# A sixth place in a one-hot ring, and weights fetched behind the tables: a DLRM tower on one core

## The chip, the cores and the metric

The kernel runs on one core of a Trainium2 chip. The metric is the device time of one execution in microseconds (us), measured from start to end of the program; the time shown for a kernel is the median of several executions. Everything below comes from one execution that was profiled.

The engines of the core run their own instruction streams and meet at semaphores: PE (TensorE, matmuls; its weight loads are listed as PEld), DVE (VectorE), ACT (ScalarE), POOL (GpSimd, which here issues the gathers) and SP (SyncE, which here issues most other DMAs).

## What is computed

For each of 2048 samples 26 rows of 128 floats are looked up in 26 tables; with the sample's dense vector these are 27 vectors. The products of all pairs of them, with the dense vector behind, go through three layers:

```python
e = jnp.stack([tbl_0[ids[:, 0]], ..., tbl_25[ids[:, 25]]], axis=1)
combined = jnp.concatenate([e, r_dense_x[:, None, :]], axis=1)
z = jnp.einsum('bfd,bgd->bfg', combined, combined)[:, _TRIU_I, _TRIU_J]
h = jnp.concatenate([z, r_dense_x], axis=1)
h = jnp.maximum(h @ W_top1 + b_top1, 0.0)     # 479 -> 512
h = jnp.maximum(h @ W_top2 + b_top2, 0.0)     # 512 -> 256
y = h @ W_top3                                # 256 -> 1
```

## The kernel before

**Chunks and rounds.** The samples are worked in 8 chunks of two tiles of 128 (NCOL = 256 columns). Ten tables of at most 1024 rows are held in SBUF, split into a high and a low part (`table_hi`, `table_lo`, float32r), and looked up by matmul; the rows of the other 16 fields are gathered from memory by indirect DMAs of POOL (L351), 32 for a chunk, into two buffers. A round takes the front of one chunk, the layers of the chunk before and the first look-ups of the next.

**Look-ups and the ring.** A look-up takes two tables at once; there are five a chunk, each of four steps. For each step DVE compares the chunk's ids with two row numbers (L542) and writes a one-hot tile of 128x1024 elements; PE multiplies it with both table parts in eight matmuls (L377). The one-hot tiles lie in a ring of `RING` = 5 places: one-hot n may be written when PE has used one-hot n - 5. ACT copies the result of a look-up into `vecs` (L617). The gathered rows get there by PE transposes into `tr_ps` (L388) and a copy by ACT; the two banks of `tr_ps` are used in turn.

**Pairs and layers.** Gram products (L402: 64 small matmuls of 26 vectors each, eight groups a chunk, four for each tile, called r = 0 to 3) go into the one bank `gram_ps`, and ACT copies each group into `work` before PE may start the next. Behind the four groups of a tile DVE does 26 transposes of 32 rows and one copy (L559, L554, "samples"), which lay the pairs out in columns; PE transposes them in three units (L420, "pairs"), ACT copies the high part, and DVE subtracts it to get the low part (L512, `pairs_lo`). Layer 1 (L424 to L426) takes three matmuls for each product (high by high, low by high, high by low); its first matmul waits until the banks of `tower_ps` are free, which the third `pairs_lo` subtraction tells. Layers 2 and 3 follow.

**The order of work** is written out by hand in lists of steps (`FIRST`, `ROUND`, `LAST`), which every engine walks, doing those steps that it has a part in. `look_up(p, h)` is half a look-up on PE, and for DVE the making of the two one-hots that lie five steps further on. A round begins with the gathered rows of tile 0, `both(2)` (the third look-up; DVE makes four one-hots), the second unit of rows, the first two pair units, `both(3)`, the third pair unit, `both(4)`, then layer 1 in four parts with the gram groups of tile 0 between; then the rows of tile 1 with layer 2 and the samples of tile 0; then the first two look-ups of the next chunk with the gram groups of tile 1 between, layer 3, and the samples of tile 1. In the first round there are no layers: `FILL` splits the ten tables (ACT copies the high part, DVE subtracts) and makes the first look-ups as the tables come.

**The weights** (six parts: four of W_top1 with its bias, two of W_top2, of 192 or 256 KB) are also split into high and low. Before, ACT fetches each part (L633) into one of the two halves of `raw_w`, which held every fourth raw table before that; ACT copies the high part and DVE subtracts (`w_lo`, L512). The fetch of parts 0 and 1 waits until eight tables are split; the fetch of parts 2 and 3 waits for the `w_lo` splits of 0 and 1, that of 4 and 5 for those of 2 and 3. ACT walks the list in order, so what stands behind such a fetch waits with it. The last fetch is followed by two small loads. SP walks its own list: tables, then for each chunk the next index tiles, the next lookup ids (`ids_bc`, L269) and the next dense vectors.

Of the kernel before, what the change touches and what calls it, by code (L numbers as in the profile page):

```python
# [35 lines left out]
KD = 2  # L36
DS = KT // KD
RING = 5
PAIRS = FIELDS * VECS // 2

# [19 lines left out]
def dlrm_tower(nc, x_cols, ids, lookup_ids, tables, lookup_tables, w1, w2, b2, w3, y):  # L60
# [12 lines left out]
    with ExitStack() as ctx:  # L73
        def sb(name, shape, dt=F32):
            return ctx.enter_context(nc.sbuf_tensor(name, shape, dt))
# [33 lines left out]
        dense_hi = sb("dense_hi", [P, NCOL], F32R)  # L109
        dense_lo = sb("dense_lo", [P, NCOL], F32R)  # L110
        hid1_hi = sb("hid1_hi", [P, M1, NCOL], F32R)
        hid1_lo = sb("hid1_lo", [P, M1, NCOL], F32R)
        w1_hi = sb("w1_hi", [P, N_P + 1, H1], F32R)
# [17 lines left out]
        raw_split = sem("raw_split")  # L131
        raw_w_loaded = [sem(f"raw_w_loaded{b}") for b in range(2)]
        raw_w_hi = sem("raw_w_hi")
# [40 lines left out]
        def of(chunk, stage, *counts):  # L174
# [5 lines left out]
        grams_of = lambda s, r: of(0, "gram", [s], [r])  # L180
        samples_of = lambda chunk, s: of(chunk, "samples", [s], range(COPIED))
        onehots = lambda first, last: [(n // (LP * DS), "onehots", n // DS % LP, n % DS) for n in range(first, last)]
        look_up = lambda p, h, chunk=0: (of(chunk, "lookup", [p], [h]) + onehots(
            chunk * NEXT + DS * p + DS // 2 * h + RING, chunk * NEXT + DS * p + DS // 2 * (h + 1) + RING))
        looked_up = lambda p, chunk=0: of(chunk, "looked up", [p])
        both = lambda p: look_up(p, 0) + look_up(p, 1) + looked_up(p)
        NEXT = LP * DS
        pairs, layer1s = of(-1, "pairs", range(N_P)), of(-1, "layer1", range(M1))
# [5 lines left out]
        ROWS = between(rows_of(1, 0) + layer2s[:1] + rows_of(1, 1) + layer2s[1:] + rows_of(1, 2), samples_of(0, 0))  # L194
        AHEAD = []
        for r in range(GR):
            AHEAD += look_up(r // 2, r % 2, 1)


            AHEAD += of(1, "first tile looked up", [r // 2]) if r % 2 else []  # L200
            AHEAD += (of(1, "second tile looked up", [0]) if r == GR - 1 else []) + grams_of(1, r)
        AHEAD += layer3s + of(1, "second tile looked up", [1]) + of(0, "dense parts")
        ROUND = START + ROWS + AHEAD + samples_of(0, 1)

        split = lambda first, last: of(0, "split", range(first, last))
        fetch = lambda *n: of(0, "fetch", n)
# [14 lines left out]
        for r in range(GR):  # L221
# [10 lines left out]
                if chunk == ahead and at[0] in ("looked up", "rows")] == [  # L232
# [13 lines left out]

        WEIGHTS = [(raw_w[0:size, c % 2, :], w1_hi[0:size, c, :], w1_lo[0:size, c, :], w1[at:at + size, :])
                   for c, (at, size) in enumerate(zip(w1_at, w1_sizes))]
# [17 lines left out]
        def _(sp):  # L266
# [96 lines left out]
        def _(pe):  # L363
            pe.wait_ge(ident_ready, 1)

            def look_up(i, p, h, first=False):
                n = TR_USE["looked up", p]
                if h == 0:
                    pe.wait_ge(tr_evac, TRS * i + n + 1)
                if h == 0 and first:  # L370
                    pe.wait_ge(raw_split, 2 * p + 2)
                for d in range(DS // 2 * h, DS // 2 * (h + 1)):
                    step = p * DS + d
                    pe.wait_ge(onehot_made, LP * DS * i + step + 1)
                    for k, t, part in product(range(KD), range(2), (table_hi, table_lo)):
                        first_k, last_k = d == 0 and k == 0, d == DS - 1 and k == KD - 1
                        last = nc.tensor.matmul(tr_ps[n % 2][:, t, 0:NCOL], part[:, 2 * p + t, d * KD + k, :],  # L377
                                                onehot[:, step % RING, k, t, :],
                                                start=first_k and part is table_hi, stop=last_k and part is table_lo)
                    last.then_inc(onehot_used if d < DS - 1 else tr_ready, 1)  # L380
# [129 lines left out]
        def _(dve):  # L510
# [13 lines left out]
            def make_onehots(i, p, d, first):  # L524
                step = p * DS + d
                if p == 0 and d == 0:
                    dve.wait_ge(*((ids_bc_first, 16) if first else (ids_bc_loaded[0], 16 * (i + 1))))
                if p == 1 and d == 0 and first:
                    dve.wait_ge(ids_bc_loaded[0], 16)
                if p == 3 and d == 0:  # L530
                    dve.wait_ge(ids_bc_loaded[1], 16 * (i + 1))

                if step >= RING:
                    used_i, used = i, step - RING
                else:
                    used_i, used = i - 1, step - RING + LP * DS
                if step >= RING or not first:
# [4 lines left out]
                nc.vector.tensor_tensor(  # L542
                    onehot[:, step % RING].rearrange("p k t n -> p k (t n)"),
                    ids_bc[:, 2 * p:2 * p + 2, :].rearrange("p t n -> p (t n)").unsqueeze(1).to_broadcast(
                        [P, KD, 2 * NCOL]),
                    row_no[:, d * KD:(d + 1) * KD].unsqueeze(2).to_broadcast([P, KD, 2 * NCOL]),
                    ALU.is_equal).then_inc(onehot_made, 1)
# [24 lines left out]
            def split_layer1(i, m, bank=None):  # L572
# [5 lines left out]

            stages = {"split": split_table, "weights": split_weights, "samples": samples,
                      "dense parts": split_dense, "pairs": split_pairs, "layer1": split_layer1,  # L580
                      "layer1 sum": lambda i, m: split_layer1(i, m, tr_ps[m // 2][:, m % 2])}

            def take_round(i, chunks, first=False, steps=ROUND):
                for chunk, stage, *at in steps:
                    if chunk in chunks:
                        if stage == "onehots":
# [28 lines left out]
        def _(act):  # L615
# [9 lines left out]

            def fetch_weights(i, n):
                raw_part, _, _, src = WEIGHTS[n]
                if n < 2:

                    act.wait_ge(raw_split, (NL - RAWS) // RAWS * RAWS + RAWS)  # L630
                else:
                    act.wait_ge(raw_w_split, n - 1)
                act.dma_start(raw_part, src).then_inc(raw_w_loaded[n % 2], 16)  # L633
                if n == len(WEIGHTS) - 1:
                    act.dma_start(w3_sb[:], w3).then_inc(weights_loaded, 16)
                    act.dma_start(b2_sb[:], b2).then_inc(weights_loaded, 16)

            def split_weights(i, n):
                act.wait_ge(raw_w_loaded[n % 2], 16 * (n // 2 + 1))
                whole, hi, _, _ = WEIGHTS[n]  # L640
                copy(hi, whole).then_inc(raw_w_hi, 1)
# [57 lines left out]
            def evac_layer3(i, s):  # L699
                if s == TILES_PER_CHUNK - 1:  # L700
# [3 lines left out]

            stages = {"split": split_table, "fetch": fetch_weights, "weights": split_weights, "looked up": evac_lookup, "rows": evac_rows,
                      "first tile looked up": lambda i, p: evac_tile_lookup(i, p, 0),
# [74 lines left out]
```

## Time and profile before

| | us |
|---|---|
| median of 3 runs (lowest, highest) | 373.73 (372.96, 375.18) |
| the profiled execution | 377.3 |
| its span, first to last instruction | 374.8 |
| PE busy | 342.5 (91%) |
| DVE busy | 278.3 (74%) |
| POOL busy | 247.9 (66%) |
| ACT busy | 151.3 (40%) |

The profiled execution took 2.5 us more than its span. Times in the rows further down count from the start of the span. A matmul's end is modelled and matmuls overlap, so that a busy PE need not run at its peak; a stretch of matmuls is better measured from start to start. The granted clock (PEclk) is a share of TensorE's full 2.4 GHz.

### The profile page before, as it was taken

Reading aid. Unit: us, or ns where it says so; the run is one execution under the profiler, and the core shown is the slowest. Engines: PE = TensorE matmul, PEld = TensorE weight load, DVE = VectorE, ACT = ScalarE, POOL = GpSimd, SP = SyncE. Lnnn points to the kernel's source line nnn. Section 1 sums busy time; section 2 is a strip of 40 time slices with the busy share of each in tenths; the row PEclk is TensorE's granted clock in tenths of the full one; section 3 lists DMA queues with packets and bytes.
Section 4 is the critical chain, followed back from the end, with each engine's and each line's share of the span. In section 5 each row is a group of like instructions: output and inputs, shape, how many; then the busy total and the mean of one; then the engine's idle time right before and its main releaser. Section 6 shows DMA issues by size and latency. Waiting matters only on the chain.

```text
span 374.8 us, 14248 instructions
## 1 busy us (share of the span) xinstructions
PE 342.5 (91%) x6320; PEld 319.1 (85%) x6320; DVE 278.3 (74%) x676; ACT 151.3 (40%) x271; POOL 247.9 (66%) x263
## 2 busy tenths in 40 slices
PE   0887977899999999999999999999999999999877
PEld 0776866889999899988999899988999899998776
DVE  4999958895679947895779948894779848863321
ACT  3454242623445252533444252523444252625312
POOL 5877777777777777777777777777777777700000
PEclk9989898999999999999999999999999999999968
DMA  6965334332224322432223322432223322200000
GB/s 223 324 219 142 99 105 107 99 69 71 54 54 115 79 61 53 115 70 68 54 59 107 88 52 60 109 85 54 58 55 114 81 59 54 70 11 3 4 0 3
DMA packets 17117, 30.97 MB, mean 83 GB/s; under 512 B 7488, under 2 KB 9152, under 8 KB 17056
## 3 DMA queue, kind: packets, MB, share of 16 engines
q0 software_dynamic: 8192, 16.79, 17.8%
q1 hardware_dynamic: 7488, 11.76, 10.5%
q10 hardware_dynamic: 1376, 1.51, 1.3%
q8 instruction: 50, 0.82, 0.9%
q14 instruction: 11, 0.09, 0.1%
HBM read 30.03 MB, written 0.01 MB: 80 GB/s over the span
## 4 chain that ended last, share of the span: by engine, by line
PE 83%; DVE 9%; ACT 3%; DMA 2%; issue 2%; ACTq 0%; SPq 0%
PE tr_ps L377 39%; PE gram_ps L402 13%; PE tower_ps L424 7%; PE tr_ps L388 7%; PE tower_ps L425 6%; PE tower_ps L426 6%; DVE onehot L542 4%; DVE work L559 3%; PE tower_ps L486 2%; PE tower_ps L420 2%; DMA work<-in_lookup_tbl 2%; DVE table_lo L512 2%; ACT work L617 1%; DVE w_lo L512 1%; PE tr_ps L424 1%
## 5 line engine op out<-in xcount | busy, mean ns | idle before, releaser
L351 POOL DMA_INDIRECT rows<-in_tbl,idx x256 | 247.1, 965 | 79.6 <-issue 76.5
L542 DVE TENSOR_TENSOR onehot<-ids_bc,row_no 128x1024 fp32r<-128x1024 int16 x160 | 185.6, 1214 | 23.1 <-PE tr_ps L377 19.6
L377 PE MATMUL tr_ps<-onehot,table_hi 128*128 128x256 f32 x640 | 167.7, 299 | 15.2 <-DVE table_lo L512 13.4
L377 PE MATMUL tr_ps<-onehot,table_lo 128*128 128x256 f32 x640 | 158.9, 286 | 0.0
L377 PEld LDWEIGHTS tr_ps<-onehot,table_hi 128*128 128x128 f32 x640 | 124.5, 195 | 21.0 <-issue 13.6
L377 PEld LDWEIGHTS tr_ps<-onehot,table_lo 128*128 128x128 f32 x640 | 125.0, 195 | 0.0
L617 ACT ACTIVATE vecs<-tr_ps 128x512 f32<-128x512 f32 (+2 forms) x94 | 72.4, 772 | 103.0 <-PE tr_ps L377 92.8
L402 PE MATMUL gram_ps<-vecs 128*26 128x26 f32 x4096 | 55.7, 191 | 8.0 <-ACT work L617 6.0
L402 PEld LDWEIGHTS gram_ps<-vecs 128*26 128x26 f32 x4096 | 45.1, 103 | 20.8 <-ACT work L617 7.4
L559 DVE STREAM_TRANSPOSE work<-work 128x32 f32<-128x32 f32 x416 | 52.5, 192 | 13.9 <-ACT work L617 13.9
L617 ACT ACTIVATE work<-gram_ps 128x208 f32<-128x208 f32 x64 | 34.5, 540 | 61.9 <-PE gram_ps L402 57.3
L388 PE MATMUL tr_ps<-ident,rows 128*128 128x128 f32 x256 | 35.0, 275 | 2.0 <-ACT vecs L617 1.8
L576 DVE SCALAR_TENSOR_TENSOR hid_lo<-tower_ps,hid_hi 128x256 fp32r<-128x256 f32 x28 | 11.3, 419 | 32.4 <-ACT hid_hi L620 20.0
L388 PEld LDWEIGHTS tr_ps<-ident,rows 128*128 128x128 f32 x256 | 28.5, 141 | 2.8 <-issue 2.1
L424 PE MATMUL tower_ps<-pairs_hi,w_hi 128*128 128x256 f32 (+1 forms) x84 | 23.7, 282 | 0.0
L425 PE MATMUL tower_ps<-pairs_lo,w_hi 128*128 128x256 f32 (+1 forms) x84 | 23.7, 282 | 0.0
L426 PE MATMUL tower_ps<-pairs_hi,w_lo 128*128 128x256 f32 (+1 forms) x84 | 23.6, 281 | 0.0
L620 ACT ACTIVATE hid_hi<-tower_ps 128x256 fp32r<-128x256 f32 x28 | 10.8, 384 | 27.4 <-PE tower_ps L426 27.4
L424 PE MATMUL tower_ps<-hid_hi,w_hi 128*128 128x256 f32 x64 | 19.2, 300 | 0.0
L425 PE MATMUL tower_ps<-hid_lo,w_hi 128*128 128x256 f32 x64 | 18.1, 283 | 0.0
L426 PE MATMUL tower_ps<-hid_hi,w_lo 128*128 128x256 f32 x64 | 18.1, 283 | 0.0
L426 PEld LDWEIGHTS tower_ps<-pairs_hi,w_lo 128*128 128x128 f32 (+1 forms) x84 | 16.0, 191 | 0.0
(55 smaller groups left out, 250.2 us busy)
## 6 DMA issues: line engine op xcount, KB each, us to landing
work<-in_lookup_tbl SPq DMA_DIRECT2D x8, 512.0 KB, 5.9
rows<-in_tbl,idx POOLq DMA_INDIRECT x256, 2.6
ids_bc<-in_lookup_ids SPq DMA_DIRECT2D x7, 384.0 KB, 4.2
ids_bc<-in_lookup_ids SPq DMA_DIRECT2D x9, 256.0 KB, 7.6
raw_w<-in_lookup_tbl SPq DMA_DIRECT2D x2, 512.0 KB, 6.6
dense_next<-in_x_cols SPq DMA_DIRECT2D x8, 128.0 KB
raw_w<-in_w_rows ACTq DMA_DIRECT2D x3, 256.0 KB
raw_w<-in_W_top ACTq DMA_DIRECT2D x2, 256.0 KB
```

Of the source, the lines that this page charges most:

```text
L351: pool.indirect_dma_start(out=rows[s][:, f, :], out_offset=None, in_=tables[IN_SLOT[f]][:, :], in_offset=bass.IndirectOffsetOnAxis(ap=idx[ ...
L377: last = nc.tensor.matmul(tr_ps[n % 2][:, t, 0:NCOL], part[:, 2 * p + t, d * KD + k, :], onehot[:, step % RING, k, t, :], start=first_k an ...
L388: last = nc.tensor.transpose(out[:, k, :], rows[s][:, f, :], ident[:])
L402: last = nc.tensor.matmul(out[j * SLOT:j * SLOT + FIELDS, k, :], vecs[:, sample, 0:FIELDS], vecs[:, sample, 1:VECS], start=True, stop=True)
L424: nc.tensor.matmul(out, w_hi, x_hi, start=first, stop=False)
L425: nc.tensor.matmul(out, w_hi, x_lo, start=False, stop=False)
L426: return nc.tensor.matmul(out, w_lo, x_hi, start=False, stop=last)
L512: return nc.vector.tensor_tensor(lo, whole, hi.bitcast(F32), ALU.subtract)
L542: nc.vector.tensor_tensor(onehot[:, step % RING].rearrange("p k t n -> p k (t n)"), ids_bc[:, 2 * p:2 * p + 2, :].rearrange("p t n -> p (t ...
L559: made = nc.vector.transpose(inter[:, s, at:at + SLOT], gram[:, f - 1, s, :])
L576: nc.vector.scalar_tensor_tensor(hid1_lo[:, m, :], src, 0.0, hid1_hi[:, m, :].bitcast(F32), ALU.max, ALU.subtract).then_inc(tower_evac[n % ...
L617: return nc.scalar.activation(out, src, ACT.Copy)
```

## The change

Three things are done at once.

- The ring gets a sixth place, `onehot_later`, in the memory of `raw_w`, which is free once all weights are split. One-hots up to number 32 still go into five places. Number 33 (counted over all chunks) is the first in the new place: it is made at the end of the first round, behind a wait for all six weight splits. From there on one-hot n waits for the use of n - 6, and each step of a round makes the one-hots six steps further on.
- All six weight parts are fetched by SP, behind the tables in its queue: parts 0 to 3 at once into memory in which the results of layer 1 (`hid1_hi`, `hid1_lo`) will lie later, parts 4 and 5 into `raw_w` behind the wait for eight table splits; the two small loads follow. ACT fetches nothing, and each part has a semaphore of its own.
- The high copies of all six parts on ACT stand between the fourth and the fifth look-up of the first chunk; the six subtractions on DVE stand behind the last gram group of tile 0, ahead of its samples. Before, the parts were split in pairs at three places: behind the second gram group of tile 0, behind its samples, and behind the last gram group of tile 1.

```diff
 RING = 5
+LATER_RING = RING + 1
...
-        raw_w = sb("raw_w", [P, 2, H1])
+        with nc.sbuf_tensor("raw_w", [P, 2, H1], F32) as raw_w:
+            pass
+
+        onehot_later = sb("onehot_later", [P, KD, 2, NCOL], F32R)
...
+        with nc.sbuf_tensor("raw_w1_0", [P, 2, H1], F32) as raw_w1_0:
+            pass
         hid1_hi = sb("hid1_hi", [P, M1, NCOL], F32R)
+        with nc.sbuf_tensor("raw_w1_1", [P, 2, H1], F32) as raw_w1_1:
+            pass
         hid1_lo = sb("hid1_lo", [P, M1, NCOL], F32R)
...
         FILL = (onehots(0, 2) + split(0, 2) + onehots(2, RING) + split(2, 4)
-                + both(0) + split(4, 6) + of(0, "dense vector") + of(0, "dense parts") + both(1) + rows_of(0, 0)
-                + split(6, 8) + both(2) + rows_of(0, 1) + split(8, 10) + fetch(0, 1) + both(3) + both(4))
-        weights = lambda n: of(0, "weights", [n])
-        FIRST = (FILL + rows_of(1, 0) + grams_of(0, 0) + grams_of(0, 1) + weights(0) + weights(1) + fetch(2, 3)
-                 + rows_of(1, 1) + grams_of(0, 2) + grams_of(0, 3) + samples_of(0, 0) + rows_of(1, 2)
-                 + weights(2) + weights(3) + fetch(4, 5)
-                 + [step for step in AHEAD if step[0] >= 0 and step[1] != "dense parts"]
-                 + weights(4) + weights(5) + samples_of(0, 1))
+                + both(0, RING) + split(4, 6) + of(0, "dense vector") + of(0, "dense parts") + both(1, RING) + rows_of(0, 0)
+                + split(6, 8) + both(2, RING) + rows_of(0, 1) + split(8, 10) + both(3, RING)
+                + of(0, "weights hi", range(N_P + 3)) + both(4, RING))
+        first_ahead = [step for step in ahead(RING) if step[0] >= 0 and step[1] != "dense parts"]
+        FIRST = (FILL + rows_of(1, 0) + grams_of(0, 0) + grams_of(0, 1) + rows_of(1, 1) + grams_of(0, 2)
+                 + grams_of(0, 3) + of(0, "weights lo", range(N_P + 3)) + samples_of(0, 0) + rows_of(1, 2)
+                 + first_ahead + samples_of(0, 1))
+
+
+        FIRST_STEPS = NEXT + 2 * DS + RING
+        FIRST += onehots(FIRST_STEPS, FIRST_STEPS + 1)
...
+            for n, (raw_part, _, _, src) in enumerate(WEIGHTS):
+                if n == N_P + 1:
+
+                    sp.wait_ge(raw_split, (NL - RAWS) // RAWS * RAWS + RAWS)
+                sp.dma_start(raw_part, src).then_inc(raw_w_loaded[n], 16)
+            sp.dma_start(w3_sb[:], w3).then_inc(weights_loaded, 16)
+            sp.dma_start(b2_sb[:], b2).then_inc(weights_loaded, 16)
             load_next_idx(0, 0)
...
+                count = LP * DS * i + step
+                before = count - (RING if count < FIRST_STEPS else LATER_RING)
+                if count == FIRST_STEPS:
+                    dve.wait_ge(raw_w_split, len(WEIGHTS))
+                elif before >= 0:
+                    used_i, used = before // (LP * DS), before % (LP * DS)
```

## Rows read from the trace of the kernel before

**Rows 1.** Busy time by stage, cut at the first layer 1 matmul of rounds; second number: length

```profile
44.00:68.70 24.70, 17.63 (x593) 16.08 (x593) 17.63 (x42) 10.01 (x20) 18.91 (x20) 0.93 0.36 96
...
83.83:125.74 41.91, 41.52 (x790) 38.93 (x791) 32.62 (x83) 16.96 (x33) 31.63 (x34) 1.00 0.30 75
...
293.48:334.84 41.36, 41.32 (x790) 38.80 (x791) 31.50 (x81) 17.06 (x32) 26.48 (x28) 1.00 0.23 56
```

Behind the length stand PE, PEld, DVE, ACT and POOL busy with their instructions, then PEclk, the DMA share and GB/s.

**Rows 2.** DVE in order of time, one round: start, duration, line, operation, idle before

```profile
195.65 0.42 DVE L512 TENSOR_TENSOR dense_lo<-dense_next,dense_hi 128x256 fp32r<-128x256 f32 x1 [1.33 <-ACT dense_hi L617]
...
199.38 4.61 DVE L542 TENSOR_TENSOR onehot<-ids_bc,row_no 128x1024 fp32r<-128x1024 int16 x4
...
204.57 4.60 DVE L542 TENSOR_TENSOR onehot<-ids_bc,row_no 128x1024 fp32r<-128x1024 int16 x4
209.10 0.41 DVE L512 TENSOR_TENSOR pairs_lo<-tower_ps,pairs_hi 95x256 fp32r<-95x256 f32 x1
```

**Rows 3.** PE in order of time: instructions behind idle time, in the fill and a round

```profile
23.48 0.35 PE L377 MATMUL tr_ps<-onehot,table_hi 128*128 128x256 f32 x1 [1.37 <-ACT vecs L617]
...
59.08 0.95 PE L402 MATMUL gram_ps<-vecs 128*26 128x26 f32 x64 [2.41 <-ACT work L617]
...
67.88 1.06 PE L388 MATMUL tr_ps<-ident,rows 128*128 128x128 f32 x8 [1.00 <-ACT vecs L617]
...
209.61 0.35 PE L424 MATMUL tower_ps<-dense_hi,w_hi 128*128 128x256 f32 x1 [0.32 <-issue]
```

**Rows 4.** The chain that ended last, same round: start, duration, what

```profile
200.99 3.74 PE tr_ps L377 x32
...
204.95 4.35 PE tr_ps L377 x32
```

**Rows 5.** ACT and its DMA issues (ACTq) in order of time, in the fill

```profile
30.54 0.86 ACTq L633 DMA_DIRECT2D raw_w<-in_w_rows  x2
...
43.15 1.98 ACT L617 ACTIVATE vecs<-tr_ps 128x512 f32<-128x512 f32 x2 [7.15 <-PE tr_ps L377]
...
47.23 1.14 ACT L617 ACTIVATE w_hi<-raw_w 128x512 fp32r<-128x512 f32 x2
...
49.64 0.66 ACT L617 ACTIVATE vecs<-tr_ps 128x512 f32<-128x512 f32 x1 [1.28 <-DVE w_lo L512]
...
58.51 0.53 ACT L617 ACTIVATE work<-gram_ps 128x208 f32<-128x208 f32 x1 [4.66 <-issue]
```

**Rows 6.** DVE in order of time, in the fill

```profile
37.22 9.13 DVE L542 TENSOR_TENSOR onehot<-ids_bc,row_no 128x1024 fp32r<-128x1024 int16 x8
...
55.77 1.28 DVE L512 TENSOR_TENSOR w_lo<-raw_w,w_hi 96x512 fp32r<-96x512 f32 x2
...
68.89 1.29 DVE L512 TENSOR_TENSOR w_lo<-raw_w,w_hi 128x512 fp32r<-128x512 f32 x2 [1.23 <-ACT w_hi L617]
70.11 3.27 DVE L559 STREAM_TRANSPOSE work<-work 128x32 f32<-128x32 f32 x26
```

**Rows 7.** DMA issues of the page: operation, count, KB each, median us to landing

```profile
work<-in_lookup_tbl SPq DMA_DIRECT2D x8, 512.0 KB, 5.9
```

**Rows 8.** DMA issues of SP in order of time, with the waits between

```profile
29.61 11.44 SPq L269 DMA_DIRECT2D ids_bc<-in_lookup_ids  x2
```

**Rows 9.** POOL's gathers in order of time

```profile
56.55 1.32 POOL L351 DMA_INDIRECT rows<-in_tbl,idx  x1 [0.30 <-issue]
...
66.94 0.94 POOL L351 DMA_INDIRECT rows<-in_tbl,idx  x1 [0.30 <-issue]
```

**Rows 10.** The gathers' tile: from the start of a gather to landing

```profile
DMA to landing us min/median/max: 2.5/2.6/4.3
```

**Rows 11.** DVE in the last round: the second group of one-hots

```profile
330.27 3.47 DVE L542 TENSOR_TENSOR onehot<-ids_bc,row_no 128x1024 fp32r<-128x1024 int16 x3
```

**Rows 12.** Busy time in two stretches of look-ups, columns as in rows 1

```profile
24.90:28.30 3.40, 3.40 (x16) 3.40 (x17) 3.40 (x4) 0.22 (x1) 2.77 (x3) 0.53 0.71 239
...
68.70:72.50 3.80, 3.80 (x35) 3.80 (x34) 3.60 (x22) 1.68 (x3) 2.89 (x4) 1.00 0.46 114
```

More of the change, by code:

```diff
@@ L131, in dlrm_tower @@
         raw_split = sem("raw_split")
-        raw_w_loaded = [sem(f"raw_w_loaded{b}") for b in range(2)]
+        raw_w_loaded = [sem(f"raw_w_loaded{n}") for n in range(N_P + 3)]
         raw_w_hi = sem("raw_w_hi")
@@ L181, in dlrm_tower @@
         samples_of = lambda chunk, s: of(chunk, "samples", [s], range(COPIED))
+        NEXT = LP * DS
         onehots = lambda first, last: [(n // (LP * DS), "onehots", n // DS % LP, n % DS) for n in range(first, last)]
[L183 to L184 removed]
+        look_up = lambda p, h, chunk=0, ring=LATER_RING: (of(chunk, "lookup", [p], [h]) + onehots(
+            chunk * NEXT + DS * p + DS // 2 * h + ring, chunk * NEXT + DS * p + DS // 2 * (h + 1) + ring))
         looked_up = lambda p, chunk=0: of(chunk, "looked up", [p])
[L186 to L187 removed]
+        both = lambda p, ring=LATER_RING: look_up(p, 0, 0, ring) + look_up(p, 1, 0, ring) + looked_up(p)
         pairs, layer1s = of(-1, "pairs", range(N_P)), of(-1, "layer1", range(M1))
@@ L194, in dlrm_tower, with ahead @@
         ROWS = between(rows_of(1, 0) + layer2s[:1] + rows_of(1, 1) + layer2s[1:] + rows_of(1, 2), samples_of(0, 0))
[L195 to L203, printed above, removed]
+        def ahead(ring):
+            steps = []
+            for r in range(GR):
+                steps += look_up(r // 2, r % 2, 1, ring)
+                steps += of(1, "first tile looked up", [r // 2]) if r % 2 else []
+                steps += (of(1, "second tile looked up", [0]) if r == GR - 1 else []) + grams_of(1, r)
+            return steps + layer3s + of(1, "second tile looked up", [1]) + of(0, "dense parts")
@@ L217, in dlrm_tower, with place @@
+        FIRST_STEPS = NEXT + 2 * DS + RING
+        FIRST += onehots(FIRST_STEPS, FIRST_STEPS + 1)
+        def place(count):
+            while count > FIRST_STEPS:
+                count -= LATER_RING
+            if count == FIRST_STEPS:
+                return onehot_later[:]
+            return onehot[:, count % RING]
         own = lambda steps: [(chunk + 1, *step) for chunk, *step in steps]
@@ L377, in look_up @@
                         last = nc.tensor.matmul(tr_ps[n % 2][:, t, 0:NCOL], part[:, 2 * p + t, d * KD + k, :],
-                                                onehot[:, step % RING, k, t, :],
+                                                place(LP * DS * i + step)[:, k, t, :],
                                                 start=first_k and part is table_hi, stop=last_k and part is table_lo)
@@ L531, in make_onehots @@
                     dve.wait_ge(ids_bc_loaded[1], 16 * (i + 1))
[L533 to L537, printed above, removed]
+                count = LP * DS * i + step
+                before = count - (RING if count < FIRST_STEPS else LATER_RING)
+                if count == FIRST_STEPS:
+                    dve.wait_ge(raw_w_split, len(WEIGHTS))
+                elif before >= 0:
+                    used_i, used = before // (LP * DS), before % (LP * DS)
                     if used % DS == DS - 1:
@@ L542, in make_onehots @@
                 nc.vector.tensor_tensor(
-                    onehot[:, step % RING].rearrange("p k t n -> p k (t n)"),
+                    place(count).rearrange("p k t n -> p k (t n)"),
                     ids_bc[:, 2 * p:2 * p + 2, :].rearrange("p t n -> p (t n)").unsqueeze(1).to_broadcast(
@@ L577, in split_layer1 @@
                                                ALU.max, ALU.subtract).then_inc(tower_evac[n % 2], 1)
-            stages = {"split": split_table, "weights": split_weights, "samples": samples,
+            stages = {"split": split_table, "weights lo": split_weights, "samples": samples,
                       "dense parts": split_dense, "pairs": split_pairs, "layer1": split_layer1,
@@ L585, in take_round @@
                     if chunk in chunks:
-                        if stage == "onehots":
+                        if stage == "onehots" and i + chunk < CHUNKS:
                             make_onehots(i + chunk, *at, first and chunk == 0)
@@ L624, in split_table @@
                 copy(table_hi[:, n].rearrange("p k d -> p (k d)"), raw[n % RAWS]).then_inc(raw_hi, 1)
[L626 to L636, printed above, removed]
             def split_weights(i, n):
-                act.wait_ge(raw_w_loaded[n % 2], 16 * (n // 2 + 1))
+                act.wait_ge(raw_w_loaded[n], 16)
                 whole, hi, _, _ = WEIGHTS[n]
@@ L703, in evac_layer3 @@
                          tower_ps[AT_3 % 2][:, 0:TILES_PER_CHUNK]).then_inc(tower_evac[AT_3 % 2], 1)
-            stages = {"split": split_table, "fetch": fetch_weights, "weights": split_weights, "looked up": evac_lookup, "rows": evac_rows,
+            stages = {"split": split_table, "weights hi": split_weights, "looked up": evac_lookup, "rows": evac_rows,
                       "first tile looked up": lambda i, p: evac_tile_lookup(i, p, 0),
```

5 lines of the change are left out of this document (3 added, 2 removed).

## The prediction

> **What bounds the kernel now.** I read the time by stages first, cutting the span where PE starts layer 1 of a round [rows 1]. From 83.83 to 293.48 five rounds follow each other, 41.93 us each in the mean (the first stands in the rows); PE is busy for all but 0.4 us of it at a granted clock of 1.00, and DVE for 32.6 us. The sixth, which reaches into the last round, takes 41.36, with PE busy for 41.32. Ahead of them, from 44 to 68.7, PE is busy for only 17.63 of 24.70 us. So there are two questions: what sets the length of a round, and who leaves PE idle before the first one.
>
> **A round.** The list of waits charges PE with next to nothing there, so I read DVE in time [rows 2]. From 195.65 it has no gap: a dense split, 26 transposes, four one-hots, two pair splits, four one-hots, and the third pair split, which ends at 209.10 + 0.41 = 209.51. PE's first layer 1 matmul starts at 209.61 [rows 3], 0.10 us behind it; the other four rounds show the same 0.10. So layer 1 waits for that split, and DVE sets the round from the last gram evacuation to layer 1. The chain of waits shows what else is late there [rows 4]: the 32 matmuls of the fourth look-up take 3.74 us, those of the fifth 4.35. Four one-hots take DVE 4.60 us, a pitch of 1.13, while PE uses one in 0.94: three steps of the fifth look-up each wait some 0.2 us for a one-hot that has just been made. This 0.6 us is what a sixth place can cure.
>
> **The fill.** Here the engines hand delays to each other. ACT [rows 5] stands in front of a fetch until DVE has split the weights that lie in the buffer: its evacuation at 49.64 comes 1.28 us late because of that, and the gram evacuation at 58.51 comes 4.66 us late, behind the split pair of DVE at 55.77 [rows 6] and the last fetch instructions. PE then waits 2.41 us for that evacuation at 59.08 [rows 3]. The last pair of splits, at 68.89, itself waiting 1.23 us, pushes the sample transposes to 70.11 [rows 6].
>
> **The change, part by part.**
> Up to 46.35 (37.22 + 9.13 [rows 6]) DVE's order stays as it is. *Hi copies*: a pair took 1.14 us [rows 5], so six take 3.4; they go to ACT's idle 7.15 us before 43.15 and cost nothing, if the last part has landed by 39.7. *Fetches*: they leave ACT and go onto SP's queue behind the tables. The last two wait for the same table split as the first two did before, and those were issued at 30.54, two in 0.86 us [rows 5]. So SP has issued them and the two small ones by about 32.4; a table twice their size landed in 5.9 us [rows 7], which puts them at 38 or sooner. Nothing waits. Queued behind them on SP are the next lookup ids, issued at 29.61 before [rows 8] and now near 33. With 5.9 us to landing they are there at 39; the fourth of the eight one-hots, from about 40.6, needs them. A late landing would make DVE wait, between 0 and 1 us; I take 0. The next index load, also behind them, has until 40: 32 gathers at 0.94 + 0.30 us [rows 9] go before its own.
>
> *Lo splits*: six in a row on DVE from 46.35, three pairs of 1.28 less overlap, until 50.1. ACT no longer copies or waits between the gram evacuations. From 47.4 two links follow (a product of about 1.0 us, an evacuation of 0.53, hand-overs: 1.63 each), and the fourth evacuation ends at 50.7. So DVE, free at 50.1, starts the first sample transposes at 50.7 and is through at 54.1. PE does two look-up steps and a gram product in turn, 1.87 and 0.95 us from 50.2 on, without the 2.41 us gap: the chunk's last product starts at 60.5, and with the half look-up that ACT takes first its evacuation ends at 62.5. DVE's eight one-hots, 8 x 1.13 from 54.1, are made at 63.1, and their places are free by then. The second sample transposes then start at 63.1 instead of 70.11.
>
> From there DVE alone needs 3.4 (samples), 1.13 for one one-hot more (the new place is first filled here; it adds to this one chain), 4.6, 0.66, 4.53 and 0.41: layer 1 could start at 77.9 instead of 83.83, 5.9 us earlier.
>
> *What is late next*: the gathers. POOL runs at its own pace, and the last gather for the second transpose unit of that round starts at 66.94 [rows 9]. A gather lands 2.6 us after its start, 2.5 to 4.3 [rows 10], here at 69.5; PE, with transposes and four look-up steps behind that evacuation, would be ready at 67.0. From those transposes PE needs 0.87, pair transposes 0.45, the fourth look-up 3.74, 0.22 and the fifth about 3.9: layer 1 at 78.7. The third pair split is through by then, so I take 78.8 and a gain of **5.0 us**. The ends are 5.9 (gathers in time) and 3.3 (landing 4.3 us after the start).
>
> Do the six splits hold up the gathers? The gather of 56.55 took 1.32 us instead of 0.94 [rows 9]; it had met the second split of 55.77, and ended 0.82 after it. So a gather was held to the end of the split that it met. On six splits two gathers would lose some 0.3 each, about what the gathers beside the first four lost before: 0. The Trainium skill (GPSIMD Engine Reference, Specifications) says that GpSimd's SBUF interfaces are shared with VectorE, with contention where a DVE instruction has two SBUF inputs, as these splits have; the 0.38 us agree. If that held a gather over the whole run of six, the sum would be 2.6 us instead of 5.6.
>
> *The rounds*: the sixth place lets the one-hots of steps 18 and 19 be made in the earlier group, so the fifth look-up goes at 0.94 a step. But between the two groups and the third pair split DVE has four and four one-hots as before, only each one further on. The split still ends at the same time, and layer 1 waits for it: PE's 0.6 us becomes 0.6 us more of waiting behind the look-up. I take **0**. Upper end: if layer 1 did not depend on that split, PE would gain 0.6 + 0.32 us a round, 4.6 in five.
>
> *The last round*: there the second group is three one-hots, from 330.27 for 3.47 us [rows 11], the third split of 0.41 follows, and PE starts layer 1 at 334.84 [rows 1], some 0.7 us behind it. Here PE is the bound, and the 0.6 us count: **0.6**; between 0 and 0.7.
>
> **Sum.** 5.0 + 0 + 0.6 = 5.6 us. The profiled execution took 377.3 (span 374.8), 3.6 above the median of the three runs; it would come to 371.7. Taken off the median, 373.73 becomes 368.1, 1.5% less. About 0.5% (1.87 us) can be told from no change.
>
> **Rivals.**
> *The place pays in every round* (layer 1 follows the look-up, not the split): 368.1 - 4.6 = 363.5. Against it stands the same 0.10 us in five rounds; for it only that 0.6 us of stretch are there. 0.08.
> *The gathers are held over the whole run of splits*: they land some 3 us later, layer 1 at 81.8, gain 2.6, time 371.1. For it: the held gather. Against: it was let in at the end of one split. 0.10.
> *The weights' traffic reaches the tables or the lookup ids*: six parts of up to 256 KB, 1.5 MB, share the DMA engines with the last two tables and the gathers. DVE has no slack up to 46.35, so what it waits there shifts its path from 77.9 on; at 4 us the gain is 2, at 6 us nothing: 373. For it, DMA traffic was dense in the fill; against, the parts stand behind the tables in the same queue. 0.07.
> *The clock*, the one on the slower side: PE's idle time before layer 1 grows from 0.32 to about 0.95 us in each round. After an idle 1.37 us at 23.48 the matmuls of 24.90 to 28.30 ran at a granted 0.53, close to the lower of the two levels (1.2 GHz); after an idle 1.00 at 67.88 those of 68.70 to 72.50 ran at 1.00, 2.4 GHz [rows 3, 12]. The new gap lies nearer to the second. A drop costs what those 16 matmuls took above the 0.117 us that one takes at full clock (3.74 / 32): 3.40 - 1.87 = 1.53 us. The time is more than 0.5% above before from five drops on; with one in each of six rounds the time is 368.1 + 9.2 = 377.3. 0.05. The Trainium skill (TensorE: Matmul & The Clock Gate, A second HAM failure mode) reports a kernel whose short idle times between groups of matmuls made the clock swing between its two levels; by that the time would be this 377. The rounds before, with 0.32 us idle and a clock of 1.00, don't show it.
>
> **How the numbers follow.** The forecast has 0.70: its own ends are gains of 3.8 and 6.6 (3.3 or 5.9 and the last round), 369.9 and 367.1. Below lies the place that pays, above the held gathers. The range 365.0 to 372.0 takes in the held gathers, the scatter of a median and a part of the way to 363.5; outside are most of the place that pays, the traffic and the clock, under 0.2. Faster by over 0.5% (below 371.9): the forecast, the place and most of the held gathers, 0.85. Within 0.5%: the rest of those and the traffic, 0.10. Slower: the clock, 0.05.
>
> **What would show it.** Right: no ACT wait for a weight split between 47 and 60; six splits on DVE at 46 to 50; the second sample transposes near 63; layer 1 of the first round near 78.8 behind a transpose unit that waited for gathers; rounds of 41.9 as before, layer 1 still 0.10 behind the third pair split, with an idle PE of 0.9 us before it; the fifth look-up in 3.8 us. Wrong: rounds shorter than 41.5 (then the split was not what layer 1 waited for); a clock under 1.00 behind layer 1's gap; DVE waiting for ids or tables before 46; gathers that take over 2 us beside the splits.

## The result, and the profile after

The changed kernel took 370.83 us (median; 369.4 to 371.98) beside 374.46 for the kernel before: a ratio of 0.9889 [0.9855, 0.9924], 1.1% less. A second measurement, on another occasion, gave 371.79 beside 374.39, 0.9930 [0.9905, 0.9956]. The forecast was 368.1 with a range of 365.0 to 372.0; so the sign and the range held, and 5.6 us of gain became 3.6 and 2.6.

The profiled execution took 369.4 (span 367.2). Its busy time by stage, with the columns of [rows 1], cut again where layer 1 starts:

```profile
44.00:68.70 24.70, 19.81 (x561) 18.10 (x561) 24.51 (x74) 9.03 (x16) 18.61 (x21) 1.00 0.23 57
77.72:119.80 42.08, 40.96 (x792) 38.67 (x791) 32.54 (x83) 17.87 (x33) 31.78 (x34) 1.00 0.29 74
287.75:328.59 40.84, 40.76 (x791) 38.75 (x792) 30.36 (x80) 16.24 (x31) 29.78 (x32) 1.00 0.23 59
328.59:367.20 38.61, 31.25 (x696) 28.22 (x694) 11.70 (x66) 13.98 (x30) 0.00 (x0) 0.96 0.01 3
```

The same view of the kernel before, behind the last of its layer 1 starts:

```profile
334.84:374.80 39.96, 32.73 (x696) 29.62 (x694) 11.69 (x66) 14.02 (x30) 0.00 (x0) 0.90 0.01 3
```

Against [rows 1], layer 1 of the first round comes 6.11 us earlier (77.72 for 83.83). The five rounds take 42.01 in the mean, 0.38 more in all; the round that reaches into the last one takes 40.84 for 41.36, 0.52 less. The remaining 1.35 us of the two spans (39.96 to 38.61) lie in the tail, which the change does not touch: the granted clock there was 0.90 before and 0.96 now. Spans of single executions therefore tell the stages, and the medians tell the sum: the profiled 377.3 of the kernel before lies above its four other executions, and 369.4 is the lowest of the four after.

The fill on DVE, in order of time:

```profile
34.89 2.35 DVE L541 TENSOR_TENSOR table_lo<-work,table_hi 128x1024 fp32r<-128x1024 f32 x2
...
46.21 3.73 DVE L541 TENSOR_TENSOR w_lo<-raw_w,w_hi 128x512 fp32r<-128x512 f32 x6
50.06 3.27 DVE L589 STREAM_TRANSPOSE work<-work 128x32 f32<-128x32 f32 x26
...
62.51 3.27 DVE L589 STREAM_TRANSPOSE work<-work 128x32 f32<-128x32 f32 x26
...
76.92 0.41 DVE L541 TENSOR_TENSOR pairs_lo<-tower_ps,pairs_hi 95x256 fp32r<-95x256 f32 x1
```

No line has idle time ahead of it (it would stand in brackets). The six splits stand in a row where DVE used to wait, as it did before by these two lines, and the second sample transposes start at 62.51 (before 70.11 [rows 6]).

```profile
47.89 1.29 DVE L512 TENSOR_TENSOR w_lo<-raw_w,w_hi 128x512 fp32r<-128x512 f32 x2 [1.53 <-ACT w_hi L617]
52.36 3.28 DVE L559 STREAM_TRANSPOSE work<-work 128x32 f32<-128x32 f32 x26 [3.18 <-ACT work L617]
```

The chain that ended last shows what set layer 1 here:

```profile
66.10 2.50 DMA rows<-in_tbl,idx
...
68.65 1.09 PE tr_ps L417 x8
69.74 0.44 PE tower_ps L449 x4
70.17 3.74 PE tr_ps L406 x32
73.92 0.22 PE tower_ps L449 x2
74.14 3.74 PE tr_ps L406 x32
77.88 0.12 PE tower_ps L453
```

It is the last gather, then PE without a gap: the link that was forecast as late next. DVE's third pair split was through at 77.33 (76.92 + 0.41), 0.39 us ahead of layer 1.

### The profile page after: what moved, and what is told of

The parts are those of the page before. It is cut to its first block, busy times and chain, and to the rows that moved or that the text cites. A ratio compares the mean times of both kernels' runs of the same rounds, so it can differ in the third digit from the quotient of the medians.

```text
span 367.2 us, 14248 instructions
## 1 busy us (share of the span) xinstructions
PE 332.1 (90%) x6320; PEld 312.0 (85%) x6320; DVE 278.0 (76%) x676; ACT 151.5 (41%) x271; POOL 246.6 (67%) x263
## 4 chain that ended last, share of the span: by engine, by line
PE 79%; POOL 9%; issue 5%; DMA 3%; DVE 1%; ACT 1%; POOLq 0%
PE tr_ps L406 36%; PE gram_ps L431 12%; POOL rows L380 9%; PE tower_ps L453 7%; PE tr_ps L417 7%; PE tower_ps L454 6%; PE tower_ps L455 6%; DMA rows<-in_tbl,idx 2%; PE tower_ps L515 2%; PE tower_ps L449 2%; DVE work L589 1%; PE tr_ps L453 1%; PE tr_ps L454 1%; PE tr_ps L455 1%; DMA idx<-in_ids 0%
## 5 line engine op out<-in xcount | busy, mean ns | idle before, releaser
L572 DVE TENSOR_TENSOR onehot<-ids_bc,row_no 128x1024 fp32r<-128x1024 int16 x138 | 160.9, 1213 | 22.1 <-PE tr_ps L406 18.7
L406 PE MATMUL tr_ps<-onehot,table_hi 128*128 128x256 f32 x552 | 140.0, 292 | 13.9 <-DVE table_lo L541 11.1
L406 PE MATMUL tr_ps<-onehot,table_lo 128*128 128x256 f32 x552 | 134.1, 282 | 0.0
L406 PEld LDWEIGHTS tr_ps<-onehot,table_hi 128*128 128x128 f32 x552 | 105.1, 190 | 16.2 <-issue 11.1
L406 PEld LDWEIGHTS tr_ps<-onehot,table_lo 128*128 128x128 f32 x552 | 105.5, 191 | 0.0
L572 DVE TENSOR_TENSOR onehot_later<-ids_bc,row_no 128x1024 fp32r<-128x1024 int16 x22 | 26.7, 1212 | 0.0
L406 PE MATMUL tr_ps<-onehot_later,table_lo 128*128 128x256 f32 x88 | 21.6, 279 | 0.0
L406 PE MATMUL tr_ps<-onehot_later,table_hi 128*128 128x256 f32 x88 | 21.6, 279 | 0.0
```

Source lines behind the costliest of these rows:

```text
L572: nc.vector.tensor_tensor(place(count).rearrange("p k t n -> p k (t n)"), ids_bc[:, 2 * p:2 * p + 2, :].rearrange("p t n -> p (t n)").unsq ...
```

## Experiments

All ratios are to the kernel before on the same chip, with 95% intervals.

**1. The changed kernel again, and with five places.** The second kernel keeps the weights' new way and gives the ring its old five places in all rounds:

```diff
-LATER_RING = RING + 1
+LATER_RING = RING
...
```

> The changed kernel once more, to narrow its interval. Forecast on record: 1.5% under before; its first four runs gave 0.989. Either theory (the sixth place pays nothing in the middle rounds, or it pays) expects 0.985 to 0.992 here; rounds from layer 1 to layer 1 of 41.7 to 42.15 us, as in its first profile.

> The changed kernel with five places all the way: no one-hot goes into the new memory, the weights stay moved. Theory (layer 1 waits for the third pair split, which comes behind the same eight one-hots with five places or six): rounds of 41.9 us as before, the fifth look-up back at 4.35 us and PE's idle time before layer 1 back at 0.3 us; only the last round gives back 0.5 us, so the time is 0 to 1 us above that of the changed kernel. Rival (the place pays in each round): 0.6 to 0.9 us more in each of five rounds, 3 to 5 us above it.

Measured: 371.79, 0.9930 [0.9905, 0.9956], and with five places 371.11, 0.9902 [0.9867, 0.9937]. The first lies just above the 0.985 to 0.992 that was expected. The second was expected 0 to 1 us above the first and came out 0.7 below, within the intervals; the 3 to 5 us of the rival are not there. So the sixth place pays nothing that can be measured. The chain shows why; first a round of the changed kernel, then one with five places:

```profile
198.87 3.74 PE tr_ps L406 x32
202.61 0.93 issue
203.54 0.36 PE tower_ps L453
```

```profile
198.16 4.40 PE tr_ps L401 x32
202.56 0.31 issue
202.87 0.35 PE tower_ps L448
```

The fifth look-up is 0.66 shorter and the idle time behind it 0.62 longer. Layer 1 starts 0.10 us behind the end of the third pair split, here as there (203.44 to 203.54 and 202.77 to 202.87). On DVE the places only change which one-hot is made in the same stretch; first the round of the changed kernel, then the split with five places:

```profile
198.50 1.21 DVE L572 TENSOR_TENSOR onehot<-ids_bc,row_no 128x1024 fp32r<-128x1024 int16 x1
199.63 1.21 DVE L572 TENSOR_TENSOR onehot_later<-ids_bc,row_no 128x1024 fp32r<-128x1024 int16 x1
200.76 2.34 DVE L572 TENSOR_TENSOR onehot<-ids_bc,row_no 128x1024 fp32r<-128x1024 int16 x2
203.03 0.41 DVE L541 TENSOR_TENSOR pairs_lo<-tower_ps,pairs_hi 95x256 fp32r<-95x256 f32 x1
```

```profile
202.36 0.41 DVE L536 TENSOR_TENSOR pairs_lo<-tower_ps,pairs_hi 95x256 fp32r<-95x256 f32 x1
```

**2. The place alone.** The kernel before with the sixth place; weights fetched and split as before.

```diff
+LATER_RING = RING + 1
...
+onehot_later = sb("onehot_later", [P, KD, 2, NCOL], F32R)
...
+FIRST += onehots(FIRST_STEPS, FIRST_STEPS + 1)
```

> The kernel before with the sixth place alone; the weights are fetched and split as before. Theory: the place pays nothing in a round, the first round pays 1.1 us of DVE for one one-hot more, the last round gains 0.5: 0 to +1 us against the kernel before, ratio 0.999 to 1.004, rounds of 41.9, the fifth look-up in 3.7 to 3.8 us and PE idle for 0.9 to 1.0 us before layer 1. Rival (the place pays 0.6 to 0.9 us in each round): 370 to 371, ratio 0.988 to 0.991.

Measured: 375.81, 1.0006 [0.9973, 1.0039]. The rounds take 41.89 in the mean. The one-hot more costs the first round what was expected: from DVE's last table split to layer 1 it takes 49.96 us for 48.88; the round that reaches into the last one is 0.74 shorter. PE waits behind the look-up as in the changed kernel:

```profile
211.03 0.36 PE L438 MATMUL tower_ps<-dense_hi,w_hi 128*128 128x256 f32 x1 [0.97 <-issue]
```

**3. The third pair split earlier.** If layer 1 waits for that split and not for the look-up, the split has to move ahead of one-hots that nobody needs yet. Here it stands behind two of the four one-hots of the second group; three one-hots of the next chunk go between the layer 1 parts.

```diff
-                 + both(3) + pairs[2:] + both(4))
+                 + of(0, "lookup", [3], [0]) + onehots(AT_3RD, AT_3RD + 2) + of(0, "lookup", [3], [1]) + looked_up(3)
+                 + pairs[2:] + onehots(AT_3RD + 2, AT_3RD + 5) + of(0, "lookup", [4], range(2)) + looked_up(4))
...
-            START += layer1s[r:r + 1] + grams_of(0, r)
+            START += layer1s[r:r + 1] + onehots(AT_3RD + 5 + r, AT_3RD + 6 + r)[:GR - 1 - r] + grams_of(0, r)
```

> The changed kernel, six places, with the third pair split moved on DVE in front of two of the four one-hots of its group, and the four one-hots of the next group spread between the layer 1 splits. Theory (the split is what layer 1 waits for): the idle 0.95 us before layer 1 goes, rounds of 40.9 to 41.2 us, 4.5 to 6 us less than the changed kernel, ratio to before near 0.973. Rival (something else of DVE or the gathers sets the round just behind the split): rounds stay at 41.6 to 42.1 and the time falls by less than 2 us.

> The same earlier split with five places. Theory: the one-hot of the last step of the fifth look-up now stands behind the split, so that PE gets it 1.1 us before the split used to end and needs 1.0 us for that step: rounds of 41.7 to 42.0, 0 to 1 us less than with five places and the old order; the place and the earlier split pay only together. Rival (the earlier split pays alone, the place is not needed): rounds near 41.1 as with six places.

Measured: with six places 363.6, 0.9717 [0.9682, 0.9751]; with five 368.9, 0.9855 [0.9829, 0.9881]. With six, one round of PE and DVE:

```profile
160.48:201.24 40.76, 40.66 (x793) 38.66 (x791) 32.82 (x83) 17.10 (x32) 30.71 (x34) 1.00 0.27 76
```

```profile
198.46 1.21 DVE L574 TENSOR_TENSOR onehot_later<-ids_bc,row_no 128x1024 fp32r<-128x1024 int16 x1
199.59 0.41 DVE L543 TENSOR_TENSOR pairs_lo<-tower_ps,pairs_hi 95x256 fp32r<-95x256 f32 x1
199.92 3.47 DVE L574 TENSOR_TENSOR onehot<-ids_bc,row_no 128x1024 fp32r<-128x1024 int16 x3
```

The split is through at 200.00, 1.24 us ahead of layer 1 at 201.24, and PE is busy for all but 0.10 us of the round: PE is the bound, and the rounds take 40.80 in the mean for 42.01. With five places the fifth look-up's last one-hot is made behind the split, and the chain returns to DVE:

```profile
200.73 0.33 DVE pairs_lo L538
201.07 1.14 DVE onehot L567
202.25 1.20 PE tr_ps L403 x8
```

So the place is worth 5.3 us (368.9 to 363.6) once layer 1 no longer waits for the split, and nothing before. The version with six places beats both kernels. With five places the early split took 2.2 us off the old order (371.11 to 368.9) where 0 to 1 was expected; the rounds, 41.71 for 41.76 in the mean, do not show it, and its cause stays open.

**4. What took the rest of the gain.** In the second measurement's profile layer 1 of the first round stood at 79.37, in the first at 77.72. The two differ at 31 to 37 us. PE in the first profile, and then in the second, at the transposes of the second unit of tile 0 of the first chunk, whose last gather had started at 24.77 and 24.85:

```profile
31.32 1.09 PE L417 MATMUL tr_ps<-ident,rows 128*128 128x128 f32 x8 [3.01 <-DMA rows<-in_tbl,idx]
```

```profile
32.83 1.97 PE L417 MATMUL tr_ps<-ident,rows 128*128 128x128 f32 x8 [4.44 <-DMA rows<-in_tbl,idx]
```

Before, they stood at 29.37 with no wait:

```profile
29.37 1.03 PE L388 MATMUL tr_ps<-ident,rows 128*128 128x128 f32 x8
```

ACT takes the evacuation of that unit ahead of the copies of tables 8 and 9, and DVE waits for those (second profile, ACT and DVE):

```profile
34.84 1.11 ACT L647 ACTIVATE vecs<-tr_ps 128x1024 f32<-128x1024 f32 x1 [5.61 <-PE tr_ps L417]
35.83 1.99 ACT L647 ACTIVATE table_hi<-work 128x1024 fp32r<-128x1024 f32 x2
```

```profile
36.91 2.36 DVE L541 TENSOR_TENSOR table_lo<-work,table_hi 128x1024 fp32r<-128x1024 f32 x2 [1.86 <-ACT table_hi L647]
```

From 28 to 32 the DMA engines were busy for 0.43 of the time before, for 0.85 in the first profile and 0.96 in the second. Two kernels tell the causes apart. One holds back the fetch of all six parts, not only of the last two, until eight tables are split; the other leaves the fetches and alters ACT's order:

```diff
-                if n == N_P + 1:
+                if n == 0:
                     sp.wait_ge(raw_split, (NL - RAWS) // RAWS * RAWS + RAWS)
```

```diff
-                + split(6, 8) + both(2, RING) + rows_of(0, 1) + split(8, 10) + both(3, RING)
+                + split(6, 8) + both(2, RING) + split(8, 10) + rows_of(0, 1) + both(3, RING)
```

> The changed kernel with the fetch of all six weight parts held back until the eighth table is split (near 30.5 us in the trace), not only that of the last two. Theory (the parts' traffic holds back the gathers of tile 0's second unit, their evacuation stands in front of ACT's last two table copies, and DVE waits for those): PE's transposes of that unit come at 29.4 to 30 as in the kernel before, ACT's copy of table 8 near 31.5, DVE's split of it at 34.9 with no wait, the weights' high copies still in ACT's idle time before 43, layer 1 of the first round at 77.5 to 78 in the trace; the time is 0 to 2 us below that of the changed kernel, a ratio of 0.986 to 0.991 to the kernel before. Rival (the wait comes from something else, such as the tables themselves): PE still waits 3 us or more near 30 and the time is that of the changed kernel. Second rival (parts fetched later land too late): DVE or ACT waits for a part behind 43, and the time is longer.

> The changed kernel with ACT's order altered alone: the copies of tables 8 and 9 stand ahead of the evacuation of tile 0's second transpose unit. Theory: PE still waits 3 to 4.5 us for the late gathers near 31, but DVE's split of table 8 starts at 34.9 whatever the gathers do; the weights' low parts end near 50 and layer 1 of the first round comes at 77.5 to 78; the time is 0 to 2 us below the changed kernel's, ratio 0.986 to 0.991. Rival (PE's own lateness decides, not DVE's wait for the tables): layer 1 stays at 78 to 79.5 and the time is the changed kernel's.

Measured: the later fetch 369.62, 0.9849 [0.9811, 0.9886]; the altered order 370.45, 0.9859 [0.9820, 0.9898]; for both 0.986 to 0.991 was expected. The later fetch, DMA share (the number ahead of the last) and PE:

```profile
28.00:32.00 4.00, 3.79 (x29) 3.57 (x27) 4.00 (x5) 1.96 (x3) 3.24 (x3) 0.87 0.23 59
```

```profile
29.77 1.04 PE L416 MATMUL tr_ps<-ident,rows 128*128 128x128 f32 x8
```

The wait is gone, and DVE's table split comes on time: layer 1 follows it by 42.84 us (35.36 to 78.20), as in the first profile (34.89 to 77.72, 42.83); before it took 48.88 (34.95 to 83.83). Here DVE's third pair split, through at 77.98, was last and not PE, which ended its look-up at 77.29; so near are the two chains. All six executions lie between 369.1 and 370.7, the fifteen of the changed kernel between 369.4 and 373.5. The other two kernels with the later fetch (experiments 5 and 6) don't wait there either, with these transposes at 29.27 and 28.61. Of the seven profiles with the early fetch all wait, six of them for 3.01 to 4.91 us. So the parts' traffic is what held the gathers. The seventh, of the first kernel in experiment 5, waits only 0.97 and has the transposes at 29.64; why it was spared stays open.

With the altered order the trace went against the theory:

```profile
33.57 1.97 PE L417 MATMUL tr_ps<-ident,rows 128*128 128x128 f32 x8 [4.91 <-DMA rows<-in_tbl,idx]
```

```profile
35.24 2.35 DVE L541 TENSOR_TENSOR table_lo<-work,table_hi 128x1024 fp32r<-128x1024 f32 x2
...
52.88 3.27 DVE L589 STREAM_TRANSPOSE work<-work 128x32 f32<-128x32 f32 x26 [2.05 <-ACT work L647]
```

```profile
32.00:36.00 4.00, 2.43 (x12) 2.43 (x13) 4.00 (x4) 0.42 (x1) 3.05 (x4) 0.59 0.87 247
36.00:40.00 4.00, 4.00 (x22) 4.00 (x22) 3.73 (x4) 0.68 (x1) 3.17 (x3) 0.55 0.43 119
```

DVE no longer waits for the tables, but PE is 4.2 us late (33.57 for 29.37) and behind that idle time worked at a granted 0.59 and 0.55 until 40; the fourth gram evacuation comes late and DVE waits for it. Layer 1 stood at 80.46. So in this trace PE's lateness, with the lower clock behind it, cost time without any wait for tables, as the rival had it. A smaller lateness cost none: with the transposes at 31.32 in the first profile and 31.64 in the kernel with five places, layer 1 came at 77.72 and 77.74. The two medians' intervals overlap, so whether the altered order helps at all stays open.

**5. The two repairs with the early split.**

> Six places with the third pair split two one-hots earlier, and ACT's copies of tables 8 and 9 ahead of the late evacuation. Theory: the two repairs act in different stages and add: rounds of 40.8 as with the early split, layer 1 of the first round near 77.5, 1 to 2 us below the early split alone (363.6), 361.5 to 363, a ratio of 0.965 to 0.971. Rival (the gathers of the next rounds or PE itself are the bound already): the same as the early split alone, 363 to 364.

> The early third pair split with six places, and all six weight parts fetched behind the eighth table split. Theory: the two act in different stages (rounds, fill) and add: PE's transposes of tile 0's second unit near 30 and no DVE wait at 35, layer 1 of the first round at 77.5 to 78.5, rounds of 40.8; 361 to 362.5 us against 363.6 for the early split alone, a ratio of 0.963 to 0.968. Rival (with the split early, PE and the gathers set the first layer 1, so the fill gains nothing more): 363 to 364.5, 0.970 to 0.973, as when the tables were put first.

Measured: with the altered order 364.62, 0.9719 [0.9681, 0.9757]; with the later fetch 364.29, 0.9719 [0.9687, 0.9751]; the early split alone had 0.9717. Neither adds anything that can be measured, so both theories, by which a repair takes off 1 to 2.6 us more, missed, and the times are those of the rivals. The trace with the altered order says little on its repair, since its gathers were hardly held (29.64); layer 1 of the first round came at 78.32. In the trace with the later fetch layer 1 of the first round came at 77.78, 1.16 earlier than with the early split alone (78.94), and its chain there was again the gather and PE:

```profile
66.10 2.56 DMA rows<-in_tbl,idx
...
68.71 1.09 PE tr_ps L419 x8
```

But its tail, from the last layer 1 start, took 39.22 at a clock of 0.93, that of the early split alone 38.62 at 0.96. So a gain of 1.2 us is seen in one stage of one execution and not in the medians; which it is stays open.

**6. The splits' place.** The later fetch, with DVE's weight splits back in three pairs:

```diff
...
-                 + grams_of(0, 3) + of(0, "weights lo", range(N_P + 3)) + samples_of(0, 0) + rows_of(1, 2)
-                 + first_ahead + samples_of(0, 1))
+                 + grams_of(0, 3) + samples_of(0, 0) + of(0, "weights lo", range(2, 4)) + rows_of(1, 2)
+                 + first_ahead + of(0, "weights lo", range(4, 6)) + samples_of(0, 1))
```

(the first pair goes behind the second gram group)

> All six parts fetched behind the eighth table split, but DVE's low copies of the weights in three pairs at their old places (behind the second gram product, behind the first sample transposes, ahead of the second ones) instead of six in a row. Theory (DVE waits for the fourth gram evacuation anyway, so a split ahead of it is free, and each one behind it moves the chain): the first pair is hidden, four splits of 0.6 us push the second sample transposes from 63.3 to 65.7 and layer 1 of the first round from 78.2 to about 80.6; 371.5 to 372.5 us, ratio 0.990 to 0.993. Rival (the last gathers and PE set that layer 1, where the splits stand does not count): 78 to 78.5, 369.6, ratio 0.985.

Measured: 372.23, 0.9933 [0.9908, 0.9958]. DVE:

```profile
46.66 1.29 DVE L541 TENSOR_TENSOR w_lo<-raw_w,w_hi 128x512 fp32r<-128x512 f32 x2
50.75 3.27 DVE L589 STREAM_TRANSPOSE work<-work 128x32 f32<-128x32 f32 x26 [2.80 <-ACT work L647]
...
54.19 1.28 DVE L541 TENSOR_TENSOR w_lo<-raw_w,w_hi 96x512 fp32r<-96x512 f32 x2
...
64.44 1.28 DVE L541 TENSOR_TENSOR w_lo<-raw_w,w_hi 128x512 fp32r<-128x512 f32 x2
65.65 3.26 DVE L589 STREAM_TRANSPOSE work<-work 128x32 f32<-128x32 f32 x26
```

The first sample transposes start at 50.75 whether two splits or six stand ahead of them (50.79 with six): the time before is a wait for ACT's gram evacuation, 2.80 with two splits ahead of it and 0.38 with six, so the four more cost nothing there. Behind it they cost nearly their full length, 4 x 0.6: layer 1 at 80.50 for 78.20, 2.3 us, and the rival, by which gathers set that layer 1, falls. From DVE's table split to layer 1 it is 45.16 here (35.34 to 80.50), 42.84 with six splits in a row and 48.88 before. So of the 6.0 us that the fill gains some 2.3 come from the splits' place; what is left, 3.7, goes with the fetches and high copies that ACT no longer stands in, and these two were not run apart.

## Why the prediction was right, and where it was not

*The fill, 5.0 us.* The mechanism held link by link. ACT's high copies fell into its idle time, the six splits began at 46.21 (forecast 46.35) and the second sample transposes at 62.51 (63.1). Layer 1 then waited for gathers and PE in the first profile, as said: 77.72 against 78.8. Of the 1.1 us of difference, 0.84 lie in the last gather, which started at 66.10 and not at 66.94 [rows 9], most of it because two gathers that had been held beside splits, at 48.56 and 56.55, no longer were; some 0.15 in the fifth look-up (3.74 for "about 3.9"). Counted from the table split, the fill gave 6.0 there and with the later fetch; in the second profile layer 1 came 4.5 us earlier than before.

*"Nothing waits" behind the fetches.* This is the step that failed. It asked when the parts land and what stands behind them on SP, and both were in time: the high copies waited for no part. It did not ask what else uses the DMA engines in those microseconds. Parts 0 to 3 were issued at 23.71, in the middle of the last gathers of tile 0, and PE could begin with them only 6.5 to 8.4 us after the start of the last one; a gather takes 2.6 [rows 10], and 4.5 had gone by anyway when PE came to them before (29.37), so 2.0 to 3.9 us were lost there (the profile of experiment 5 with 0.97 us of waiting is left aside). The rival "the weights' traffic reaches the tables or the lookup ids" had the traffic right and the victim wrong: tables and ids came in time, and the gathers it named only as company. What DVE waited, 1.86 us in the second profile, moved its path as that rival says. By execution layer 1 stood up to 2.7 us later than in the first profile (77.72, 79.37, and 80.46 with the altered order). With the early traffic taken away (experiment 4) the time is 0.9849 of the kernel before, or 5.7 us of 375.31, where the sum was 5.6. So by these medians the missing 2 to 3 us of gain were lost in this one term, though within the sum the fill was a microsecond too small; the kernel with the later fetch and the changed one were not timed side by side.

The Trainium skill (DMA: Bandwidth & Descriptors, Issuing engines are not separate DMA queues) says that transfers started by the scalar, sync and gpsimd engines run on the same 16 DMA engines and interleave. The runs agree: POOL's gathers land late when SP's fetches are in flight, and PE waited 0.97 to 4.91 us for them.

*Gathers beside six splits, 0.* Gathers were held beside splits, but the term was mis-sized the other way. Before, two gathers beside splits had taken 1.44 and 1.32 us instead of 0.94, 0.87 more in all; now one of the stretch took longer, and the next did not:

```profile
47.20 1.11 POOL L380 DMA_INDIRECT rows<-in_tbl,idx  x1 [0.30 <-issue]
48.62 0.94 POOL L380 DMA_INDIRECT rows<-in_tbl,idx  x1 [0.31 <-issue]
```

It was held by 0.17 us, not over the run of splits of 3.73; that rival falls, and the gathers gained 0.7 us where no change was forecast. The Trainium skill (GPSIMD Engine Reference, Specifications) says that GpSimd's SBUF interfaces are shared with VectorE, with contention where a DVE instruction has two SBUF inputs; at 0.17 us the trace agrees only weakly.

*The rounds, 0.* Right, with its reason: layer 1 stays 0.10 behind the third pair split (203.03 + 0.41 to 203.54), the idle time before it is 0.93 where 0.95 was forecast, and experiments 1 and 2 show the place to pay nothing. The upper end, 0.92 a round if the split were not awaited, was measured in experiment 3 as 1.13 (41.93 to 40.80); where the other 0.2 come from was not looked into.

*The last round, 0.6.* It gave 0.52.

*The clock.* The rival falls: with 0.93 to 0.98 us idle ahead of layer 1 in five rounds the granted clock was 1.00 in every round. The swing between two clocks that the Trainium skill (TensorE: Matmul & The Clock Gate, A second HAM failure mode) reports of a kernel with short idle times between groups of matmuls did not come to bear.

*The bounds.* 371.1 for held gathers and 373 for traffic stood in the range or just above it; the measured 370.83 and 371.79 lie near its upper end. By the traces it was the traffic that moved them there, while the range reached so far for gathers held by splits, which did not come. That the time stayed in the range is in part luck.

## What to carry to other kernels

A transfer that is moved earlier into a fill is costed against every other transfer that is in flight then, those of other queues too: here a gather with 2 us in hand was the victim, and through one evacuation it delayed tables that had long landed. A deeper ring pays only where its consumer is the last to be awaited; here it was worth nothing until a subtraction was moved ahead of two one-hots, and 5 us then. Work put in front of a wait that stays is free up to the length of the wait; behind it, here, four splits cost nearly their full length.

## What was not expected of the hardware

PE's idle time ahead of the late transposes did not always lower the clock: behind 3.01 us idle in the first profile the granted clock from 32 to 36 was 1.00; behind 3.27 in the kernel with five places, 4.44 in the second measurement and 4.91 with the altered order it was 0.60, 0.60 and 0.59. And the same fetches held the same gathers by different amounts from one execution to the next: the transposes of that unit stood at 31.32, 31.64, 32.83 and 33.57 in these four, and at 29.64 in one of experiment 5.
